# Last layer of a decoder: gathers tied to the scores of the supertile ahead, preparation and tail moved behind them

### Which function is being tuned?

```
x = x + attn(layernorm(x))
x = x + moe8(layernorm(x), ctx)         # y of the two chosen experts, weighted and added
# last layer, h = layernorm(x)
scores = sigmoid(h @ gate_w.T)          # 32 experts
combine = weights of the top 8 of the 4 best groups, normalised, x 2.5
g = silu(h @ w_gate[e].T); u = h @ w_up[e].T
routed = sum_e (g * u * combine[:, e]) @ w_down[e].T
out = x + routed + (silu(h @ sh_gate.T) * (h @ sh_up.T)) @ sh_down.T
```

### Which lines change?

In `SLOTS` a number is the step within the supertile ahead (negative: one supertile earlier; 17 and more: into the supertile itself). All gathers of a supertile are issued together, behind a wait for the scores of the supertile ahead of it, and its sums follow at once. The statistics stand at step 3 of the supertile ahead, the rest of the preparation follows from there; the tail's transposes and the residual move from steps 12 and 13 of the next supertile to steps 2 and 3 of the one after that, but for the last two supertiles. The waits that guard bank 7 are set anew. In the start, supertile 1 is gathered behind the scores of supertile 0, and its statistics, at step 4 before, are at step 5.

```diff
--- before.py
+++ after.py
@@ -83,19 +83,28 @@
 NBG = NP2 // BG
 
 
-SLOTS = dict(cmbA=-3, cmbB=-3, paggr=-2, prstd=-2, pnb=0, pxn=1, pxT_ps=3, pxT=3, fxl=4, lg=5, lgS=5, back=6, sc=7, rt_a=8,
-             rt_b=9, rt_c=10, rt_d=11, c_ps=15, cT=15, accS=11, tp=12, x2=13)
-
-
-FIRST = dict(cmbA=4, cmbB=4, paggr=4, pnb=5, pxn=6, pxT_ps=8, pxT=8, fxl=9, lg=10, lgS=10, back=11, sc=11, rt_a=12, rt_b=13,
-             rt_c=14, rt_d=15, c_ps=18, cT=18)
+SLOTS = dict(cmbA=3, cmbB=3, paggr=3, prstd=4, pnb=5, pxn=5, pxT_ps=7, pxT=7, fxl=8, lg=9, lgS=9, back=10, sc=11, rt_a=12,
+             rt_b=13, rt_c=14, rt_d=15, c_ps=18, cT=18, accS=11, tp=19, x2=20)
+LAST_TP, LAST_X2 = 13, 14
+
+
+FIRST = dict(cmbA=5, cmbB=5, paggr=5, prstd=5, pnb=6, pxn=7, pxT_ps=9, pxT=9, fxl=10, lg=11, lgS=11, back=12, sc=12, rt_a=13,
+             rt_b=14, rt_c=15, rt_d=16, c_ps=18, cT=18)
 
 
 def steps_at(i, p):
 
     steps = [(name, 1) for name, s in FIRST.items() if divmod(s, NC2) == (i, p)]
     return steps + [(name, j) for name, s in SLOTS.items() if name not in ("accS", "tp", "x2")
-                    for j in [i + 1 if s >= 0 else i + 2] if s % NC2 == p and 2 <= j < NS]
+                    for j in [i + 1 - s // NC2] if s % NC2 == p and 2 <= j < NS]
+
+
+def tail_at(i, p, name, last):
+
+    if (i, p) == (NS - 1, last):
+        return [NS - 2]
+    late, at = divmod(SLOTS[name], NC2)
+    return [i - 1 - late] if p == at and 0 <= i - 1 - late < NS - 2 else []
 
 
 def weighted_at():
@@ -657,22 +666,23 @@
 
             for t in range(TPS):
                 gather(0, t)
-            gather(1, 0)
             rstd(0)
-            for t in range(1, TPS):
+            pool.wait_ge(F["sc"], 1)
+            for t in range(TPS):
                 gather(1, t)
             for h in range(2):
                 combine(1, h)
-            rstd(1)
             for i in range(NS):
                 for p in range(NC2):
                     for name, j in steps_at(i, p):
                         if name == "prstd":
                             rstd(j)
-                    if i + 2 < NS and p % 2 == 0 and p < 8:
-                        gather(i + 2, p // 2)
-                    if i + 2 < NS and p in (8, 9):
-                        combine(i + 2, p - 8)
+                    if i + 2 < NS and p == SLOTS["sc"]:
+                        pool.wait_ge(F["sc"], i + 2)
+                        for t in range(TPS):
+                            gather(i + 2, t)
+                        for h in range(2):
+                            combine(i + 2, h)
 
 
         @block.scalar
@@ -1372,8 +1382,8 @@
                     for name, j in steps_at(i, p):
                         if name in prep:
                             prep[name](j)
-                    if i >= 1 and p == SLOTS["x2"]:
-                        residual(i - 1)
+                    for j in tail_at(i, p, "x2", LAST_X2):
+                        residual(j)
                     if n >= 3:
                         gated(n)
                     for m in steps[n]:
@@ -1723,8 +1733,7 @@
 
             def to_tokens(j):
                 pe.wait_ge(F["accS"], j + 1)
-                if j + 2 < NS:
-                    pe.wait_ge(F["sc"], j + 3)
+                pe.wait_ge(F["cT"], min(j + 3, NS))
                 for t in range(TPS):
                     ins = transpose(bank[7][:, t * P:(t + 1) * P], accS[:, t * P:(t + 1) * P])
                 ins.then_inc(F["tp"], 1)
@@ -1733,6 +1742,8 @@
                 pe.wait_ge(F["pxn"], j + 1)
                 if j >= 1:
                     pe.wait_ge(F["cT"], j)
+                if j >= 3:
+                    pe.wait_ge(F["x2"], j - 2)
                 if j == 0:
                     pe.wait_ge(F["pxv"], 1)
                     for t in range(TPS):
@@ -1756,8 +1767,6 @@
 
             def prep_c(j):
                 pe.wait_ge(F["cw"], j + 1)
-                if j >= 2:
-                    pe.wait_ge(F["x2"], j - 1)
                 transpose(bank[7][:, 0:P], cw[:, :, :].rearrange("p t e -> p (t e)")).then_inc(F["c_ps"], 1)
 
             pe.wait_ge(s_f2l, NG)
@@ -1777,8 +1786,8 @@
             for i in range(NS):
                 for p in range(NC2):
                     n = i * NC2 + p
-                    if i >= 1 and p == SLOTS["tp"]:
-                        to_tokens(i - 1)
+                    for j in tail_at(i, p, "tp", LAST_TP):
+                        to_tokens(j)
                     for name, j in steps_at(i, p):
                         if name == "pxT_ps":
                             prep_x(j)
```

### What does the profiler show before the change?

How to read it: one execution, slowest core, us unless ns; L and a number is a source line. 1 busy time by engine, 2 the same in 40 slices (tenths; PEclk the granted TensorE clock), 3 DMA queues, 4 the chain that set the end, 5 groups by cost and what they waited for, 6 DMA issues and landing times.

```text
span 705.4 us, 11039 instructions
## 1 busy us (share of the span) xinstructions
PE 654.7 (93%) x3466; PEld 469.8 (67%) x3466; DVE 491.4 (70%) x1262; ACT 379.4 (54%) x699; POOL 339.5 (48%) x418
## 2 busy tenths in 40 slices
PE   8988888887699999999987999999999999999997
PEld 7655555554587888888865656666666666666663
DVE  4687788899516666666676697858585767858573
ACT  3574677564119999999843634352534444343221
POOL 6034788778775555665448666351707153000000
PEclk9998999998899999999999999999999999999999
DMA  8920040000144676775111845544546454434370
GB/s 216 326 104 0 16 120 35 31 32 35 46 122 115 205 214 203 198 207 164 46 58 36 187 101 136 141 117 124 134 116 144 110 144 122 129 100 120 108 184 25
DMA packets 74871, 84.14 MB, mean 119 GB/s; under 512 B 15345, under 2 KB 43995, under 8 KB 74814
## 3 DMA queue, kind: packets, MB, share of 16 engines
q1 hardware_dynamic: 69688, 74.93, 38.9%
q0 software_dynamic: 4288, 8.40, 4.0%
q10 hardware_dynamic: 838, 0.11, 0.1%
HBM read 64.48 MB, written 18.87 MB: 118 GB/s over the span
## 4 chain that ended last, share of the span: by engine, by line
PE 65%; DVE 11%; DMA 4%; POOL 4%; issue 3%; ACT 2%; SPq 1%; DVEq 0%; ACTq 0%
PE pair_banks L1721 16%; PE bank L1488 10%; PE bank L1490 10%; PE bank L1489 10%; PE pair_banks L1390 4%; PE score_banks L1490 4%; PE score_banks L1489 4%; PE score_banks L1488 4%; DMA bcb<-c_rows 2%; POOL x_sorted L553 2%; DVE smax L1139 2%; DVE xsb L1125 2%; DVE ssum L1131 1%; PE bank L1528 1%; POOL yg L634 1%
## 5 line engine op out<-in xcount | busy, mean ns | idle before, releaser
L905 ACT ACTIVATE r_s<-bank 128x512 f32<-128x512 f32 x136 | 80.9, 598 | 149.8 <-PE bank L1490 148.4
L1721 PE MATMUL pair_banks<-t_s,Dn 128*128 128x512 f32 x272 | 137.2, 592 | 0.6 <-DVE t_s L1324 0.6
L1316 DVE TENSOR_TENSOR rc_s<-r_s,score_banks 128x512 f32<-128x512 f32 x90 | 61.6, 685 | 51.7 <-ACT r_s L905 48.4
L1488 PE MATMUL bank<-fxh,Gh 128*128 128x512 f32 x136 | 93.9, 690 | 0.0
L1329 DVE TENSOR_TENSOR t_s<-rc_s,bcb 128x512 f32<-128x512 f32 x128 | 89.4, 700 | 1.4 <-PE pair_banks L1721 0.8
L634 POOL DMA_INDIRECT yg<-y_sorted,posi x64 | 64.0, 999 | 30.8 <-issue 18.4
L553 POOL DMA_INDIRECT x_sorted<-xsb,posi x64 | 63.6, 994 | 27.2 <-DVE xsb L1125 14.0
L1721 PEld LDWEIGHTS pair_banks<-t_s,Dn 128*128 128x128 f32 x272 | 51.2, 189 | 16.4 <-issue 5.3
L1211 DVE TENSOR_TENSOR h1l<-score_banks,h1h 128x512 fp32r<-128x512 f32 x46 | 31.8, 692 | 31.5 <-ACT score_banks L851 31.5
L1490 PE MATMUL bank<-fxh,Gl 128*128 128x512 f32 x136 | 53.7, 395 | 0.0
L1489 PE MATMUL bank<-fxl,Gh 128*128 128x512 f32 x136 | 53.7, 395 | 0.0
(11 more groups left out here) (314 smaller groups left out, 1695.1 us busy)
## 6 DMA issues: line engine op xcount, KB each, us to landing
bcb<-c_rows SPq DMA_DIRECT2D x128, 256.0 KB, 4.1
wraw<-in_L_xattn_W SPq DMA_DIRECT2D x46, 256.0 KB, 2.8
x_sorted<-wraw SPq DMA_DIRECT2D x1, 5888.0 KB, 17.5
xg<-x_sorted SPq DMA_DIRECT2D x23, 256.0 KB, 3.4
y_sorted<-ysb SPq DMA_DIRECT2D x23, 256.0 KB, 2.7
ctxb<-in_ctx SPq DMA_DIRECT2D x8, 256.0 KB, 5.6
out<-x_all SPq DMA_DIRECT2D x8, 256.0 KB, 4.2
x_all<-in_x SPq DMA_DIRECT2D x2, 512.0 KB, 5.7
```

The source lines that it names most:

```text
L905: act.activation(r_s[:, n % RB2, :], bank[n % 3][:, :], ACT.Silu).then_inc(F["act"], 1)
L1316: tt(rc_s[:, n % CB2, :], r_s[:, n % RB2, :], bank[3 + n % 3][:, :], ALU.mult).then_inc(F["rc"], 1)
L1488: mm(dst, wh, xh, start=start, stop=False)
L1721: mm(bank[6][:, :], Dn[:, weights_of(p), :], t_s[:, n % TB2, :], start=(p == 0), stop=(p == NC2 - 1))\
```

### How long did it take before?

| what | us |
|---|---|
| median of 3 runs | 706.16 (703.48 to 706.39) |
| the profiled execution | 707.1 |
| its span | 705.4 |
| TensorE matmuls busy | 654.7 (93%) |
| VectorE busy | 491.4 (70%) |
| ScalarE busy | 379.4 (54%) |
| GpSimd busy | 339.5 (48%) |

### Did it help?

The edit cost 0.74% of the run time.

The changed kernel takes 710.51 us (median of 15 runs, 709.38 to 713.60), the kernel before 706.37 us in the same comparison (15 runs, 700.88 to 708.93). The ratio, which is not the quotient of the two medians, is 1.0074, with a 95% interval of 1.0055 to 1.0093: slower by 0.7%, about 5 us.

The account below looks back on a forecast made before the run. The prediction took TensorE to bound the last layer, with time lost only at its start: 706.2 + 5.6 (late gathers of supertile 1) - 0.3 = 711.5 us, range 708.3 to 714.0 us.

Parts of the forecast that it names:

- The chain: Start of the last layer: late gathers and sums of supertile 1 hold VectorE, then TensorE; loss 5.6 us.
- The forecast delay of the sums: Start of the layer: GpSimd finishes the sums of supertile 1 at 395.8 us, 7.1 us later than before.
- 7.1 - 1.5 = 5.6: Start of the layer: delay of the sums less one step of six up products done ahead of the transposes, in us.
- VectorE's own wait: At the statistics of step 5, reached at about 390.2 us, VectorE waits some 5 us for GpSimd's sums.
- The sum: Whole kernel: 706.2 + 5.6 - 0.3 = 711.5 us.
- moving them by some steps should bring nothing there: Steady stretch of the last layer: moved gathers, preparation and tail gain nothing, as TensorE has no idle time in 40 us.
- the order of work on GpSimd: Start of the layer: the first reciprocal root no longer queues behind two gathers, worth 0.1 us at most.
- 0.3 us off in all: Whole kernel: the deduction of 0.3 us in the forecast time, beside a gain of at most 0.1 us for the first root.
- The way to the other side: After the start: TensorE makes the delay good and VectorE's routing is less slowed; about 707.5 us, chance within 0.5% 0.17.

### Why the prediction held, and which of its terms missed

**The outcome and its cause.** The prediction was 711.5 us, in a range of 708.3 to 714.0; the kernel took 710.51 us, slower by 0.74% (0.55 to 0.93%). The main cause is GpSimd's wait for the scores of supertile 0 ahead of the gathers of supertile 1. With this wait alone taken out of the changed kernel the time is that of before, ratio 1.0000 (0.9973 to 1.0027), and the last layer is 5.75 us shorter in the trace (341.84 in place of 347.59 us); the change had made it 6.84 us longer.

**The chain was seen rightly.** The prediction said: the gathers of supertile 1 come late and so do its sums, VectorE waits in order at the statistics of step 5, the gated products behind them don't free the banks of the up products, and TensorE runs dry. The trace of the changed kernel has each link: VectorE idle for 4.39 and 2.88 us until GpSimd's sums, and TensorE idle for 4.49 us until the gated product and 1.05 us until the normalised rows. The forecast delay of the sums was 7.1 us against the scores; it was 17.1 - 10.2 = 6.9. The transposes came 6.9 us later too, with one step of gate and up products now ahead of them, so that TensorE was 5.7 us late at the gate product right behind them, where 7.1 - 1.5 = 5.6 had been forecast. VectorE's own wait was taken for some 5 us and was 7.3: it came to the statistics 9.4 us behind the scores and not 11.7, since the product of step 4, which before stood behind the statistics, now went ahead of them. The sum didn't use this number.

**The step that missed: "moving them by some steps should bring nothing there".** This was said of the gathers, preparation and tail of the later supertiles, from a steady stretch without idle time of TensorE. It holds from the first accumulator on: both kernels take 261.28 us from the first read of an accumulator to the last. But supertile 2 is still prepared within the start, where TensorE had two short waits, of 0.81 and 0.38 us. With the start of the layer put back and all later supertiles left moved, the kernel ran at 0.9973 (0.9949 to 0.9998) of the time before, and the layer was 1.76 us shorter. The steady stretch did not stand for the first two supertiles.

**The term mis-sized: the order of work on GpSimd.** The prediction took it for a gain of at most 0.1 us that the first root is no longer behind two gathers. No gain shows: from the first gather to the scores it is 18.34 us in place of 18.37, and 18.39 to 18.52 in the other kernels with this order. But the two gathers moved behind the root, and the sums of supertile 1 end later by them: with the wait for the scores taken out they end 12.6 us behind the scores, where it was 10.2 before. In that kernel the start of the change still cost 2.85 us against the start of before (a layer of 341.84 against 338.99 us), the later step of the statistics included; the two were not run apart. The sum took 0.3 us off in all, and gave a reason for 0.1 of it only.

**A cost left out: the clock.** The sum had only idle time in it. TensorE's granted clock was 1.00 in this stretch before; after the stall of 4.5 us it was 0.50, and its matmuls took 0.63 us in place of 0.39 until about 401 us. That is the greater part of how the 5.7 us behind the transposes became 7.5 by the start of supertile 1. With 27 small matmuls put into the two waits the clock stayed at 1.00 and the layer was 1.24 us shorter in one trace, a part of the gain going into a longer wait for data; the timed ratio, 1.0103 (1.0072 to 1.0134), does not resolve it.

**The sum, as the traces have it.** 5.75 us for the first wait, 2.85 for the rest of the start, less 1.76 for the later supertiles: 6.84 us, where the prediction had 5.6 - 0.3 = 5.3. These are differences between four kernels, so they close by their making, and each holds for the kernel that it was taken in: with the late start, moving the later supertiles was worth 3.1 us and not 1.76. The timed ratio gives 5.2 us (3.9 to 6.6), and the 6.84 us of the one trace lie just above that, which no run explains. That the forecast time is so close is thus partly luck: the terms left out have either sign. The two profiled spans are only 4.0 us apart, since the layer began at 359.83 us in the trace of before and at 356.99 in that of after, with the same code up to there; in the six other kernels it began at 355.8 to 358.3.

**The way to the other side did not come.** It was said that TensorE might make the delay good, being short of finished products there before as well. VectorE's routing of supertile 0 did go faster without GpSimd's sums beside it (one of its products took 0.29 us in place of 0.71), and TensorE was 0.5 us ahead by step 5; but the stall, which ends with GpSimd's sums, took that up. In supertile 1, where the waits of 0.81 and 0.38 us went and one of 0.97 us came, 0.6 us of the 7.5 were made good. From the first accumulator on TensorE has no slack to catch up with: what was lost by then is lost to the end.

### What carries over to other kernels?

Where one engine is busy without a gap, time is lost only in the stretches before it is full; so price a change of order from the first iterations, not from the steady ones, which took the same time here to the hundredth of a microsecond. The waits put on the helping engine cost nothing in the steady state of this kernel, where it has slack (GpSimd is busy for 17.7 of 40 us), but the first round has no lead: give it its own, earlier order. Here the best of the kernels was the one with the early start and the late steady order, at 0.9973 of the time before.

### What did the runs show of the hardware?

TensorE's granted clock fell from 1.00 to 0.50 within a stall of 4.5 us, and rose again some 7 us after its work had begun anew, over a second wait of 1 us. The Trainium skill, "TensorE: Matmul & The Clock Gate", section "What's actually happening", says that the throttled state is the default and activity releases it, with 1.2 and 2.4 GHz as the two levels; the windows of the changed kernel agree, with 0.50 and 1.00. In the kernel that has the late start alone, with the root of supertile 1 ahead of the next gathers, it was at 0.50 a second time behind a wait of 2.8 us. Small matmuls whose results nobody reads kept it at 1.00 in both runs that had them in the waits. Each of them, 128 columns in f32, stands in the profile as two instructions and took 0.22 us at full clock (38 in 8.4 us), which is to be known before they are counted out for a wait.

VectorE's product of two operands in SBUF took 1.25 and 1.06 us in place of 0.68 while GpSimd weighted and added; the product with one operand in PSUM kept its 0.69 beside it. The loss is not always VectorE's: beside GpSimd's sums of supertile 2 in the changed kernel (417 to 425 us) the same product took 0.68 to 0.80 us, while two of GpSimd's four additions took 1.04 and 1.05 us in place of 0.73. The Trainium skill, "GPSIMD Engine Reference", section "Key points", states that GpSimd shares its SBUF interfaces with VectorE, with contention for VectorE's instructions with two SBUF inputs; these rows agree with it.
